# Turning the summed rows with VectorE's 32x32 transposes and small transfers instead of TensorE

## What was changed

In phases 2 and 3 no chunk is transposed by TensorE, but for the last one. VectorE transposes the sums in 32x32 squares, mostly straight from PSUM; sixteen SBUF-to-SBUF transfers of 32 partitions x 1 KB then move the squares to their places, issued by SyncE two per unit among the loads. The sides are turned over in the same way in phase 1, folded with x, and kept by rows in `below`; the other rows are added to them there, and `below` keeps x1 in full precision, so that phase 3 adds it in one step instead of two. ScalarE scales phase 3's turned rows by the inverse degrees. The halves of y are made once and last in the places of x and y through phase 2; the ring serves phase 1 only, and its places hold squares and messages later. PSUM is handed on when the squares are made. The order of the units in phases 2 and 3 changes a little. The core of the diff (SyncE issues the same transfers for the sides and for phase 3):

```diff
...
-    groups.append((1, (I,), I, False))
-    for k in range(NC - 3):
-        groups += [(1, (I,), k, True), (2, (0,), k, False)] + [(2, (1,), k, False)] * (k > 0)
-    groups += [(1, (I,), NC - 3, True), (1, (I,), NC - 2, True)]
-    for k in range(NC - 3, NC):
-        groups += [(2, (0,), k, False), (2, (1,), k, False)]
+    groups += [(1, (I,), 0, True), (1, (I,), I, False), (2, (0,), 0, False)]
+    for k in range(1, NC - 4):
+        groups += [(1, (I,), k, True), (2, (0,), k, False), (2, (1,), k, False)]
+    groups += [(1, (I,), k, True) for k in range(NC - 4, NC - 1)]
+    groups += [(2, (r,), k, False) for k in range(NC - 4, NC - 1) for r in (0, 1)]
+    groups += [(2, (0,), NC - 1, False), (2, (1,), NC - 1, False)]
     for I in range(2, NC, 2):
-        for J in range(I, NC):
-            groups += [(2, (I,), J, False)] + [(2, (I + 1,), J, False)] * (J > I)
+        groups.append((2, (I,), I, False))
+        groups += [(2, (r,), J, False) for J in range(I + 1, NC - 1) for r in (I, I + 1)]
+        groups += [(2, (I,), NC - 1, False), (2, (I + 1,), NC - 1, False)]
         if I < NC - 2:
             groups += [(3, (0,), I - 2, False), (3, (0,), I - 1, False)]
     groups += [(3, (1,), J, False) for J in range(NC - 4)]
-    for J in (NC - 4, NC - 2):
-        groups += [(3, (c,), J + k, False) for c in (0, 1) for k in (0, 1)]
+    groups += [(3, (c,), J, False) for J in range(NC - 4, NC - 1) for c in (0, 1)]
+    groups += [(3, (0,), NC - 1, False), (3, (1,), NC - 1, False)]
...
+        if unit.phase == 2:
+            continue
         half = unit.u // HALF
-        for op in ((0, 1) if unit.dual else (0,) if unit.phase == 1 else (1,)):
+        last_use = unit.dual and unit.row == NC - 1
+        if last_use and unit.u == 0:
+            lasting_before[n - LASTING_AHEAD] = unit.chunk
+        for op in ((0, 1) if unit.dual and not last_use else (0,)):
             mine = (op, unit.chunk, half)
             at, group = latest.get(mine, (0, -2))
             if group < unit.group - 1:
                 at = len(splits)
-                splits_before.setdefault(max(0, n - W_AHEAD), []).append(at)
+                ahead = LASTING_AHEAD + 2 + half * (HALF - 1) if last_use else W_AHEAD
+                splits_before.setdefault(max(0, n - ahead), []).append(at)
...
-        feats, x1_hi = twins("feats", N)
-        y, x1_lo = twins("y", N)
+        feats, feats_hi = twins("feats", N)
+        y, feats_lo = twins("y", N)
...
+        squares = (turn[:, :], spare2[:, 0:CHUNK])
+        msgs = (spare[:, 0:CHUNK], spare[:, CHUNK:2 * CHUNK])
...
+        def by_square(place):
+            return place.rearrange("p (b t i) -> p t b i", t=UNITS, i=SQUARE)
+        def as_summed(place):
+            return place.rearrange("p (t b j) -> p t b j", b=SQUARES, j=SQUARE)
+        def turned_over(place):
+            return place.rearrange("p (a t i) -> p t a i", t=UNITS, i=SQUARE)
+        def by_rows(place):
+            return place.rearrange("p (t a i) -> p t a i", a=SQUARES, i=SQUARE)
...
-        COPY = {1: 6, 2: 6, 3: 6}
-        TURN = {1: 5, 2: 8, 3: 6}
-        TAKE = {1: 12, 2: 14, 3: 13}
-        ADD_HI, ADD_LO = TAKE[3] + 3, TAKE[3] + 6
-        STATS = {2: (TAKE[2] + 1, TAKE[2] + 2), 3: (ADD_LO + 3, ADD_LO + 6)}
+        LAST = NC - 1
+        COPY, TURN, TAKE = 6, 5, 12
+        KEEP, SIDE_SQUARE, SIDE_SWAP, FOLD = 14, 16, 24, 32
+        SQUARED, SWAPPED = 6, 14
+        SCALE_MSG, ADD = 22, {2: 20, 3: 25}
+        STATS = {kind: (at + 1, at + 2) for kind, at in ADD.items()}
         MOMENTS = {kind: last + 1 for kind, (_, last) in STATS.items()}
         SHIFT = {kind: at + 11 for kind, at in MOMENTS.items()}
         NORM = {kind: at + 9 for kind, at in SHIFT.items()}
         ROUND, LOWER = NORM[2] + 3, NORM[2] + 4
-        STORE = NORM[3] + 14
+        STORE = NORM[3] + 13
+        PIECES_A_UNIT = 2
+        X_AGAIN = begins[1, 3]
+        LAST_HALVES = ends[1, NC - 1] + 38
+        lasting_before[LAST_HALVES] = LAST
...
+            def piece(into, source, k):
+                a, b = divmod(k, SQUARES)
+                return (into[b * SQUARE:(b + 1) * SQUARE, a * PIECE:(a + 1) * PIECE],
+                        source[a * SQUARE:(a + 1) * SQUARE, b * PIECE:(b + 1) * PIECE])
...
+                    I = due(2, n, SWAPPED + after)
+                    if I is not None:
+                        if after == 0:
+                            sp.wait_ge(squared, norm_no(2, I) + 1)
+                        for k in pieces:
+                            into, source = piece(chunk_of(feats, I), squares[norm_no(2, I) % 2], k)
+                            sp.dma_start(into, source).then_inc(swapped[norm_no(2, I) % 2], 16)
...
+                if n == X_AGAIN:
+                    sp.wait_ge(scale_step, NR + 1)
+                    sp.dma_start(rows_of(0), x_chunks[0]).then_inc(x_again, 16)
...
+            def lasting_hi(J):
+                if J < NC - 1:
+                    act.wait_ge(w_lo_ready, split_of[begins_dual[J] + HALF, 0] + 1)
+                if J:
+                    act.wait_ge(folded, J)
+                act.wait_ge(y_ready, J + 1)
+                act.activation(chunk_of(feats_hi, J), chunk_of(y, J), ACT.Copy).then_inc(y_hi_ready, 1)
+            def copy_out(I):
+                act.wait_ge(unit_done, ends[1, I])
+                if I:
+                    act.wait_ge(turned, I)
+                if I > 1:
+                    act.wait_ge(folded, I - 1)
+                act.activation(turn[:, :], flat(main_of(1, I)), ACT.Copy).then_inc(turn_ready, 1)
             def keep_side(I):
                 act.wait_ge(small_loaded, 48)
-                act.activation(chunk_of(below, I), flat(side_of(I)), ACT.Identity,
-                               bias=bias_sb[:, :]).then_inc(side_kept, 1)
+                act.wait_ge(turned, I + 1)
+                act.activation(turn[:, :], flat(side_of(I)), ACT.Identity, bias=bias_sb[:, :]).then_inc(side_kept, 1)
+            def keep_first():
+                act.wait_ge(unit_done, ends[2, 0])
+                act.activation(chunk_of(feats, 0), flat(main_of(2, 0)), ACT.Identity,
+                               bias=bias_sb[:, :]).then_inc(first_kept, 1)
+            def scale_msg(c):
+                act.wait_ge(deg_step, 6)
+                wait_swapped(act, norm_no(3, c))
+                for t in range(UNITS):
+                    mine = turned_over(msgs[c % 2])[:, t]
+                    at = c * UNITS + t
+                    done = act.activation(mine, mine, ACT.Copy, scale=inv_deg[:, at:at + 1])
+                done.then_inc(msg_scaled, 1)
...
+            def square_side(I):
+                dve.wait_ge(side_kept, I)
+                dve.transpose(by_square(chunk_of(below, I)), as_summed(turn[:, :])).then_inc(side_squared, 1)
+            def fold(I):
+                dve.wait_ge(side_swapped, I * SWAP)
+                dve.tensor_tensor(by_rows(chunk_of(below, I)), turned_over(turn[:, :]), by_rows(chunk_of(feats, I)),
+                                  ALU.add).then_inc(folded, 1)
+            def lasting_lo(J):
+                dve.wait_ge(y_hi_ready, J + 1)
+                dve.tensor_tensor(chunk_of(feats_lo, J), chunk_of(y, J), chunk_of(feats_hi, J).bitcast(F32),
+                                  ALU.subtract).then_inc(y_lo_ready, 1)
+            def square(phase, I):
+                e = norm_no(phase, I)
+                if e == 0:
+                    dve.wait_ge(folded, NC - 1)
+                    dve.wait_ge(first_kept, 1)
+                    source = chunk_of(feats, 0)
+                else:
+                    dve.wait_ge(unit_done, ends[phase, I])
+                    source = flat(main_of(phase, I))
+                if e >= 2:
+                    wait_swapped(dve, e - 2)
+                dve.transpose(by_square(squares[e % 2]), as_summed(source)).then_inc(squared, 1)
             def add_below(I):
-                dve.wait_ge(unit_done, ends[2, I])
-                dve.wait_ge(turned, turn_no(2, I))
-                dve.wait_ge(side_kept, I)
-                dve.tensor_tensor(turn[:, :], flat(main_of(2, I)), chunk_of(below, I), ALU.add).then_inc(turn_ready, 1)
-
-            def add_x(I):
-                dve.wait_ge(turned, turn_no(2, I) + 1)
-                dve.tensor_tensor(rows_of(I), by_tile(main_of(2, I)), by_row(feats, I),
-                                  ALU.add).then_inc(summed, 1)
-
-            def take_msg(c):
-                dve.wait_ge(turned, turn_no(3, c) + 1)
-                dve.tensor_tensor(rows_of(c), by_tile(main_of(3, c)), per_row(inv_deg, c),
-                                  ALU.mult).then_inc(msg_step, 1)
-
-            def add_x1_hi(c):
-                dve.wait_ge(msg_step, 2 * c + 1)
-                dve.tensor_tensor(rows_of(c), rows_of(c), by_row(x1_hi, c).bitcast(F32),
-                                  ALU.add).then_inc(msg_step, 1)
-
-            def add_x1_lo(c):
```

(197 more changed lines are left out.)

## The computation

```python
xw  = x @ weight
Vxw = adj @ xw
scale = sum(d_list * filt * d_list, axis=0)
x1  = layernorm(x + adj @ (scale[:, None] * Vxw) + bias)
msg = adj.T @ x1
inv_deg = where(isinf(1 / adj.sum(axis=0)), 0, 1 / adj.sum(axis=0))
out = layernorm(x1 + msg * inv_deg[:, None])
```

## Baseline

| | |
|---|---|
| median of 3 runs | 2141.55 us (2141.53 to 2141.94) |
| the profiled execution | 2141.98 us, span 2140.2 us |
| TensorE busy | 2122.1 us (99%) |
| VectorE busy | 1749.6 us (82%), between 1150 and 1450 us 293.4 of 300 us |
| ScalarE busy | 1559.9 us (73%) |
| DMA | 326 GB/s over the span, 380 between 1150 and 1450 us, 385 between 1450 and 1800 us |
| granted TensorE clock | 0.998 of full speed |
| chain that ended last | PE 99% |

### One profiled run, no edit

The page is one execution under the profiler, slowest core; times in us unless marked ns, Lnnn a source line. Parts: engine busy times, 40 slices in busy tenths (PEclk is TensorE's granted clock), DMA queues, the critical chain, the costliest instruction groups (busy, mean ns, idle before and its releaser), DMA issues.

```text
span 2140.2 us, 26071 instructions
## 1 busy us (share of the span) xinstructions
PE 2122.1 (99%) x9472; PEld 1759.4 (82%) x9472; DVE 1749.6 (82%) x1834; ACT 1559.9 (73%) x2184; POOL 92.2 (4%) x24
## 2 busy tenths in 40 slices
PE   8999999999999999999999999999999999999998
PEld 6888888888888888888888888888888888888886
DVE  7988786766675755676759999999999999899897
ACT  7887676766564644665657897978877887888886
POOL 0000000000000000000000101011001020020210
PEclk9999999999999999999999999999999999999999
DMA  9999787887776766787879999999999999999996
GB/s 385 409 409 372 251 306 244 280 294 237 265 256 208 237 224 194 258 278 273 294 248 353 376 386 371 388 372 373 390 377 379 400 386 390 393 384 388 388 387 246
DMA packets 198497, 698.27 MB, mean 326 GB/s; under 512 B 20704, under 2 KB 37472, under 8 KB 191328
## 3 DMA queue, kind: packets, MB, share of 16 engines
q1 hardware_dynamic: 197792, 696.34, 89.5%
q10 hardware_dynamic: 576, 0.26, 0.0%
HBM read 692.32 MB, written 4.19 MB: 325 GB/s over the span
## 4 chain that ended last, share of the span: by engine, by line
PE 99%; DMA 0%; DVE 0%; issue 0%; SPq 0%; ACT 0%; POOLq 0%; POOL 0%; ACTq 0%; DVEq 0%
PE acc L704 97%; PE acc L665 1%; PE acc L674 1%; DMA raw<-AT 0%; PE acc L758 0%; PE acc L761 0%; ACT hi L414 0%; DVE below L535 0%; POOLq L142 0%; POOL rstd L357 0%; SPq L322 0%; DVE stats L543 0%; SPq L312 0%; ACT below L442 0%; PE acc L682 0%
## 5 line engine op out<-in xcount | busy, mean ns | idle before, releaser
L595 DVE TENSOR_TENSOR raw_r<-raw,hi 128x1024 fp32r<-128x1024 f32 x1312 | 1538.7, 1222 | 124.2 <-ACT hi L417 68.8
L417 ACT ACTIVATE hi<-raw 128x1024 fp32r<-128x1024 f32 x800 | 834.1, 1058 | 210.3 <-DMA raw<-A 122.2
L704 PE MATMUL acc<-hi,w_hi 128*128 128x512 f32 x2048 | 596.9, 390 | 9.2 <-ACT hi L414 9.2
L704 PE MATMUL acc<-raw_r,w_hi 128*128 128x512 f32 x2048 | 595.1, 390 | 0.0
L704 PE MATMUL acc<-hi,w_lo 128*128 128x512 f32 x2048 | 595.0, 390 | 0.0
L414 ACT ACTIVATE hi<-raw 128x1024 fp32r<-128x1024 f32 x512 | 534.8, 1048 | 31.4 <-DMA raw<-AT 30.3
L704 PEld LDWEIGHTS acc<-hi,w_hi 128*128 128x128 f32 x2048 | 384.5, 188 | 88.8 <-issue 7.0
L704 PEld LDWEIGHTS acc<-hi,w_lo 128*128 128x128 f32 x2048 | 385.2, 188 | 80.3
L704 PEld LDWEIGHTS acc<-raw_r,w_hi 128*128 128x128 f32 x2048 | 384.9, 188 | 80.4 <-DVE raw_r L595 0.4
L704 PE MATMUL acc<-hi,feats_r 128*128 128x512 f32 x1016 | 314.0, 390 | 0.0
L704 PE MATMUL acc<-hi,y_r 128*128 128x512 f32 x1016 | 312.9, 389 | 0.0
(11 more groups left out here) (65 smaller groups left out, 237.0 us busy)
## 6 DMA issues: line engine op xcount, KB each, us to landing
raw<-AT SPq DMA_DIRECT2D x690, 512.0 KB, 5.0
raw<-A SPq DMA_DIRECT2D x512, 512.0 KB, 5.4
raw<-AT SPq DMA_DIRECT2D x55, 1024.0 KB, 10.2
feats<-x SPq DMA_DIRECT2D x16, 256.0 KB, 10.4
out<-below SPq DMA_DIRECT2D x7, 512.0 KB, 6.8
out<-below SPq DMA_DIRECT2D x2, 256.0 KB, 2.3
below<-d ACTq DMA_DIRECT2D x1, 96.0 KB, 4.7
below<-filt ACTq DMA_DIRECT2D x1, 96.0 KB, 5.5
```

The lines of the kernel that those rows point to most:

```text
L417: act.activation(slot(hi, n, HI_RING), slot(raw, n, RAW_RING), ACT.Copy).then_inc(hi_ready, 1)
L595: dve.tensor_tensor(slot(lo, n, RAW_RING), slot(raw, n, RAW_RING), slot(hi, n, HI_RING).bitcast(F32), ALU.subtract).then_inc(lo_ready, 1)
L704: done = pe.matmul(acc[into][:, h, :], w, tile[:, h * BANK:(h + 1) * BANK], start=start, stop=False, skip_group_check=True)
```

## On the chip

Slower: a run takes 0.62% more time than it did.

The change took 2155.38 us (median of 4 runs, 2152.58 to 2156.77) against 2141.74 before: a ratio of 1.0062, 95% interval 1.0045 to 1.0079. It is slower by 13.6 us, outside the predicted range and on the other side of it. The profiled execution took 2154.43 us (span 2152.6).

A forecast was written before the change was run, and what follows sets the result against it. The prediction took TensorE to bound the kernel through phases 2 and 3: 2141.5 before, minus 13.5 for transposes leaving its stream, plus 0.5 for small waits, gives 2128.5 us, between 2126 and 2138.

The forecast's parts named there:

- What is saved: TensorE's stream, phases 2 and 3: fifteen groups of eight transposes leave, 0.90 us each, 13.5 us saved.
- TensorE waits for nothing but phase 1's start, so only its own stream counts: Whole span: TensorE waits twice, 9.2 us together, on phase 1's first units; time rises only by new waits.
- small transfers priced by their bytes: Phases 2 and 3: small transfers move 512 KB a chunk, like an output chunk's store, which lands without a TensorE wait.
- The term of 0.5 us for small waits: TensorE, after the change: 0.5 us added for what delay rings and buffered units do not cover.
- Rings and buffered units cover most of what the pieces: Loads beside the small transfers: rings and buffered units cover most of the delay, leaving 0.5 us.
- VectorE has room: VectorE, nearly full in phase 2, loses y's repeated splits there and one of three adds in phase 3; no size given.
- Phase 1's sides cost nothing: Phase 1: the side's transposes and folds go there, where VectorE has room; no cost was counted.
- The strongest way to the other side: Pieces crowd loads, or SyncE and VectorE await each other: 22 turnings at 0.8 us, 17.6 us, 2146 us; slower: chance 0.10.

## Afterwards

### Why the prediction was wrong

The forecast was 2128.5 us, between 2126 and 2138; the kernel took 2155.4, against 2141.7 before. The main cause of the slower time is the number of transfers that SyncE issues. Each turning was given sixteen of 32 KB. With the same 512 KB and the same 1 KB runs in two transfers, and all else as changed, the kernel took 2129.1 us (the squares then stay in their own partitions, and the sums come out wrong). With sixteen idle transfers of 64 B a turning added to that, it took 2174.2, and the kernel before took 2153.4 with sixteen idle transfers of 2 KB added. The trace of the change shows how: one load and two small transfers take SyncE 1.81 us, and TensorE uses a unit up in 1.36.

- *What is saved: right.* The forecast was 15 groups of eight transposes at 0.90 us, 13.5 us. The change took just that out of TensorE's stream, and the kernel with two transfers a turning came out at 2129.1 us, 12.4 under the kernel before and 0.6 from the forecast of 2128.5.
- *TensorE waits for nothing but phase 1's start, so only its own stream counts: true of before, not after.* That it did not wait rested on a reserve that the forecast did not size. A place of the ring comes free 12 units, 16.3 us, before its next unit is done; in the trace of before landing took 5.4, rounding 1.1, the remainder 1.2, the last matmuls 0.8, which leaves about 7.8 us, an estimate. With the change the loads were issued 8.2 to 9.0 us late at three pairs of rows of phase 2 that end together and 10.6 at the fourth, and the new waits came to some 27 us, where the forecast had left 0.5.
- *The step that failed: small transfers priced by their bytes.* The term of 0.5 us for small waits rested on this: the sixteen transfers of a turning move 512 KB, as the store of an output chunk does, and the store did no harm. But the store is one issue of 0.43 us and the turning sixteen of about 0.59. What mattered was SyncE's line: 0.58 for the load and 1.14 for two small transfers, 1.81 us a unit with the gaps, against TensorE's 1.36. The trace before held no price of a small issue, but it held a warning: at the 0.33 us of a load three issues a unit would already fill 1.0 of the 1.36 us, and at the store's 0.43 us 1.3. The forecast counted their bytes and never their number.
- *"Rings and buffered units cover most of what the pieces" (the small transfers) "delay": wrong, since little gives the time back.* After each burst of small transfers the DMA ran at about 409 GB/s, against a need of 385: 0.08 us a unit. Pairs of rows in phase 2 end 88, 72 and 40 units apart, so the reserve was still low when the next pieces came, or when ScalarE and VectorE did their work in one go. The worst stretch was 1470 to 1515 us, where the pieces of rows 6 and 7 came 40 units behind those of rows 4 and 5.
- *VectorE has room: right as long as the loads are on time.* Its transposes took 1.24 us each, as much as an addition (1.22), and its busy time fell from 1749.6 to 1741.7 us. With the loads late, TensorE waited 32 times, 11.0 us in all, for VectorE's remainder, in units of 1.9 us that hold a remainder and a block of statistics; with two transfers a turning it waited twice, 0.6 us.
- *Phase 1's sides cost nothing: right*, though their sixteen issues took 0.59 us as well. Many of its units take 2.7 us, and the DMA moved 241 to 276 GB/s between 200 and 1000 us with the change, far from 409, which leaves room to win a lag back. In the same kernel the same transfers hurt in phases 2 and 3, where the DMA was near its highest rate.
- *The strongest way to the other side* (the pieces crowd the loads, which run near 385 GB/s, or SyncE and VectorE wait for each other's turnings, at 0.8 us for each of 22, 2146 us) named the place, and put half the price: 26.3 us for fifteen chunks is 1.75 us a chunk, and none for the sides. The crowding came first at SyncE's issues, before the DMA's rate. SyncE did wait for VectorE's squares behind phase 1, 8.5 us in four waits, 5.8 at the longest; what these cost was not tested alone, and the kernel before lost 11.9 us to idle transfers with no squares to wait for. Its chance was put at 0.10.

The Trainium skill, "Trainium Kernel Development and Optimization", section Key Constraints, says that issuing from several engines "only saves the sequencer's issue time"; here that time was what ran short, 1.81 us a unit against 1.36. No run here issued the pieces from another engine. The Trainium skill, "DMA: Bandwidth & Descriptors", section Bandwidth, under Measured, calls transfers under 64 KB dominated by descriptors; its figures are of loads issued from GpSimd. The outcome here agrees, as sixteen transfers of 32 KB a turning were dear and two of 256 KB were not; but 512 runs of 1 KB in two transfers came within 0.6 us of the forecast, and sixteen idle transfers of 64 B more a turning cost 45 us, in bursts where the loads landed within about 5 us of their issue. There the issues were dear.

With the sixteen transfers issued one per unit, and SyncE 0.19 us late on average instead of 1.09, the kernel took 2139.9 us, 15.5 less than with the change. The other 10.7 us over the kernel with two transfers are not settled. Its trace shows SyncE waiting 8.6 us for two chunks' squares, and the DMA moving 375 GB/s where the units and their small transfers needed 410, with the loads issued on time. So a small transfer has a price at the DMA too, by estimate 0.2 us, which shows where SyncE is not the limit.

### What to carry to other kernels

Count transfers as well as bytes: add up the time of the issues on the queue that also carries the loads, per unit of work, and compare the sum with the time in which the bottleneck uses up a unit. A reserve in the rings is spent once; whether it comes back is the gap between the highest rate seen in the trace and the rate needed, here 409 against 385 GB/s. When an engine is 99% busy, what leaves its stream counts only while its operands still arrive in time.

### What the runs showed of the hardware that I had not expected

- A DMA issue on SyncE took 0.50 to 0.59 us in most cases whether it moved 32 KB over 32 partitions or 64 B in one, 0.60 us for 256 KB in 1 KB runs; a load of 512 KB took 0.33 us alone and 0.58 us between small ones.
- VectorE's 32x32 transposes of 128x1024 float32 took 1.24 us, from PSUM or from SBUF.
- A transfer of 64 B in one partition did not go as one packet: the trace has 32 packets more for each, all of 4 B (240 such transfers, 7680 packets).
- One 32 KB transfer beside each 512 KB load brought the DMA from 409 to 375 GB/s, with the loads issued on time (sixteen transfers a turning, one per unit).
